# A two-layer transformer with mixtures of experts: the expert groups in one stretch, the shared tiles and the projection behind them

**Trace summary.** The page is one execution under the profiler, slowest core; times in us unless marked ns, Lnnn a source line. Parts: engine busy times, 40 slices in busy tenths (PEclk is TensorE's granted clock), DMA queues, the critical chain, the costliest instruction groups (busy, mean ns, idle before and its releaser), DMA issues.

```text
span 422.8 us, 8713 instructions
## 1 busy us (share of the span) xinstructions
PE 410.5 (97%) x2974; PEld 365.8 (87%) x2974; DVE 313.3 (74%) x924; ACT 249.6 (59%) x678; POOL 168.7 (40%) x290
## 2 busy tenths in 40 slices
PE   7999999999999999999999999999999999998993
PEld 6888879999999999999999999999998877565693
DVE  5867576777787888887877777746688997556586
ACT  3657641886868878786967689333224622365330
POOL 4530002655454555555554530101155304669510
PEclk9999999999999999999999999999999999999999
DMA  7950011601010101001000000000069921599474
GB/s 212 324 211 2 0 50 52 197 4 51 2 50 2 51 2 51 2 3 51 2 0 2 2 0 2 15 26 12 14 244 350 380 92 48 189 304 359 84 172 154
DMA packets 23787, 39.83 MB, mean 94 GB/s; under 512 B 2560, under 2 KB 19264, under 8 KB 22976
## 3 DMA queue, kind: packets, MB, share of 16 engines
q1 hardware_dynamic: 22352, 37.31, 26.0%
q0 software_dynamic: 1392, 1.97, 2.6%
HBM read 33.90 MB, written 5.37 MB: 93 GB/s over the span
## 4 chain that ended last, share of the span: by engine, by line
PE 86%; DVE 5%; DMA 4%; ACT 2%; issue 1%; SPq 1%; POOL 0%; DVEq 0%; POOLq 0%
PE bank L1000 21%; PE bank L1002 20%; PE bank L1001 20%; PE bank L1171 5%; PE bank L1183 3%; PE bank L1162 3%; PE bank L1416 2%; PE bank L1377 2%; PE bank L1213 2%; PE bank L1397 1%; DMA expert_rows<-arena,rank 1%; DMA arena<-expert_rows 1%; DMA arena<-in_L_attn_Wq 1%; PE bank L1321 1%; DVE X L1948 1%
## 5 line engine op out<-in xcount | busy, mean ns | idle before, releaser
L618 POOL TENSOR_TENSOR arena<-arena,rinv 128x384 f32<-128x384 f32 x64 | 53.0, 828 | 81.0 <-DVE rinv L1688 80.9
L1000 PE MATMUL bank<-XTl,WA 128*128 128x512 f32 (+1 forms) x126 | 52.0, 412 | 0.9 <-DVE arena L1557 0.8
L1002 PE MATMUL bank<-XTh,WA 128*128 128x512 f32 (+1 forms) x126 | 49.1, 390 | 0.0
L1001 PE MATMUL bank<-XTh,WA 128*128 128x512 f32 (+1 forms) x126 | 49.1, 389 | 0.0
L819 ACT ACTIVATE PT<-bank 128x256 fp32r<-128x256 f32 x64 | 24.5, 382 | 34.0 <-PE bank L1171 34.0
L1692 DVE TENSOR_TENSOR PT<-bank,PT 128x256 fp32r<-128x256 f32 x64 | 27.2, 425 | 18.8 <-ACT arena L820 18.8
L1000 PE MATMUL bank<-WA,XTh 128*128 128x256 f32 x128 | 38.3, 299 | 0.0
L609 POOL CAST Q<-arena 128x128 fp32r<-128x128 f32 x64 | 18.7, 292 | 47.0 <-PE bank L1002 47.0
L1001 PE MATMUL bank<-WA,XTl 128*128 128x256 f32 x128 | 35.7, 279 | 0.0
L1002 PE MATMUL bank<-WA,XTh 128*128 128x256 f32 x128 | 35.7, 279 | 0.0
L1680 DVE CUSTOM_DVE_ANT_0 arena<-bank,posm 128x128 f32<-128x128 f32 x64 | 18.1, 283 | 20.9 <-PE bank L1002 20.9
(11 more groups left out here) (347 smaller groups left out, 1421.4 us busy)
## 6 DMA issues: line engine op xcount, KB each, us to landing
arena<-in_experts_up SPq DMA_DIRECT2D x6, 1408.0 KB, 10.5
arena<-in_experts_down SPq DMA_DIRECT2D x6, 512.0 KB, 6.4
expert_rows<-arena SPq DMA_DIRECT2D x2, 1152.0 KB, 12.2
arena<-in_L_attn_Wk SPq DMA_DIRECT2D x8, 256.0 KB, 2.7
arena<-in_L_attn_Wv SPq DMA_DIRECT2D x8, 256.0 KB, 3.2
arena<-in_L_attn_Wo SPq DMA_DIRECT2D x1, 2048.0 KB, 8.3
arena<-expert_rows SPq DMA_DIRECT2D x8, 256.0 KB, 5.2
XT<-in_experts_up SPq DMA_DIRECT2D x2, 704.0 KB, 7.9
```

The costliest lines, as they stand in the source:

```text
L618: pool.tensor_tensor(pr, pr, r[:, :, None].to_broadcast([P, 3, P]), ALU.mult).then_inc(s_p, 1)
L1000: pe.matmul(dst, wh, xl, start=start, stop=False)
L1001: pe.matmul(dst, wl, xh, start=False, stop=False)
L1002: return pe.matmul(dst, wh, xh, start=False, stop=stop)
```

**Starting point.**

| | before |
|---|---|
| median of 3 runs | 423.88 us (423.75 to 424.15) |
| profiled execution, its own time | 424.48 us |
| its span in the trace | 422.8 us |
| TensorE busy with matrix products | 410.5 us (97%) |
| VectorE busy | 313.3 us (74%) |
| ScalarE busy | 249.6 us (59%) |
| GpSimd busy | 168.7 us (40%) |
| chain that ended last | TensorE 86%, VectorE 5%, DMA 4% |
| one load of a group's up weights | 1408 KB |
| one load of a group's down weights | 512 KB and 192 KB |

**Task.**

```python
def _L0_attn_ref(x, Wq, bq, Wk, bk, Wv, bv, Wo, bo):   # 16 heads of 128, causal
    ...
def _L0_ffn_ref(x, W, bias, rw1, rb1, rw2, rb2, A, B, gates):   # dense layer + 2 of 16 low-rank experts
    ...
def _L1_attn_ref(x, weight_qkv, weight_proj):
    ...
    scores = jnp.einsum('bhqd,bhkd->bhqk', q, k) * scale
    scores = jnp.where(causal, scores, jnp.float32(-jnp.inf))
    probs = jax.nn.softmax(scores, axis=-1)
    attn = jnp.einsum('bhqk,bhkd->bhqd', probs, v)
    attn = attn.transpose(2, 0, 1, 3).reshape(seq * batch, NUM_HEADS * HEAD_DIM)
    out = attn @ weight_proj.T
    ...
def _L1_ffn_ref(hidden_states, Wr, Wg, Wu, Wd, Wsg, Wsu, Wsd, Wse):
    E, K = (32, 4)
    F, FS = (176, 704)
    CAP = 32
    ...
    probs = jax.nn.softmax(x @ Wr, axis=-1)
    topw, topi = jax.lax.top_k(probs, K)
    topw = topw / jnp.sum(topw, axis=-1, keepdims=True)
    shared = silu(x @ Wsg) * (x @ Wsu) @ Wsd
    shared = shared * jax.nn.sigmoid(x @ Wse)
    ...
    g = silu(jnp.einsum('ech,ehf->ecf', xe, Wg))
    u = jnp.einsum('ech,ehf->ecf', xe, Wu)
    ye = jnp.einsum('ecf,efh->ech', g * u, Wd)
    y_pair = ye[sel, posc] * (w * valid)[:, None]
    out = shared.at[tok].add(y_pair)
    ...
x = L0_attn_x                                          # (4, 256, 256) float32
xn = _layernorm(x, axis=-1)
x = x + _L0_attn_ref(xn, ...) + _L0_ffn_ref(xn, ...)
xn = _layernorm(x, axis=-1)
x = x + _L1_attn_ref(xn, ...) + _L1_ffn_ref(xn, ...)
return x
```

**Patch.** EXPERT_STEPS gets another order: all ups, turns, downs and merges of the 8 groups follow each other closely; of the shared tiles only `sd` 0 stays among the ups, 1 and 2 come among the last downs and merges, and 3 to 7 behind the last down. The sync engine asks for the weights of groups 4 to 7 as up 4, up 5, down 4, up 6, down 5, up 7, down 6, down 7. The exponential of the last scores is taken earlier, followed by a one-column silu. The split of the projection's weights moves forward. GpSimd's share of the values is interleaved with the scatters in another way, and GpSimd now adds the rows of the second table to X; VectorE adds those of the first, tile by tile, each just ahead of that tile's final sum. In the first layer two preparations of low parts on VectorE are moved by some instructions, and in the second layer `g_low(1)`.

```diff
-EXPERT_STEPS = [("table", 0), ("shared", (8, 1))] + [("shared", (q, k)) for q in (9, 10) for k in range(2)]
-EXPERT_STEPS += [("slots", 0), ("shared", (11, 0)), ("shared", (11, 1)), ("slots", 1), ("sd", 0), ("up", 0), ("slots", 2), ("up", 1),
-                 ("turn", 0), ("slots", 3), ("up", 2), ("ranks", 0), ("down", 0), ("turn", 1), ("slots", 4), ("up", 3), ("merge", 0),
-                 ("down", 1), ("turn", 2), ("copy", 0), ("sd", 1), ("merge", 1), ("split", 0), ("weigh", 0), ("down", 2), ("turn", 3), ("copy", 1),
-                 ("split", 1), ("split", 2), ("sd", 2), ("merge", 2), ("split", 3), ("down", 3), ("up", 4), ("slots", 5), ("copy", 2), ("merge", 3),
-                 ("split", 4), ("sd", 3), ("split", 5), ("turn", 4), ("split", 6), ("copy", 3), ("up", 5), ("slots", 6), ("down", 4),
-                 ("sd", 4), ("mask", 0), ("values", 0), ("merge", 4), ("turn", 5), ("copy", 4), ("up", 6), ("slots", 7), ("values", 1), ("down", 5),
-                 ("values", 2), ("turn", 6), ("sd", 5), ("merge", 5), ("copy", 5), ("down", 6), ("up", 7), ("values", 3), ("merge", 6), ("copy", 6),
-                 ("sd", 6), ("turn", 7), ("ao", 0), ("down", 7), ("ao", 1), ("sd", 7), ("add", 7)]
+EXPERT_STEPS = [("table", 0), ("shared", (8, 1)), ("shared", (9, 0)), ("shared", (9, 1)), ("weigh", 0), ("shared", (10, 0)), ("shared", (10, 1)),
+                ("slots", 0), ("shared", (11, 0)), ("shared", (11, 1)), ("slots", 1)]
+EXPERT_STEPS += [("up", 0), ("slots", 2), ("up", 1), ("weighed", 0), ("turn", 0), ("slots", 3),
+                 ("up", 2), ("ranks", 0), ("down", 0), ("turn", 1), ("slots", 4), ("weighed", 1),
+                 ("up", 3), ("merge", 0), ("copy", 0), ("down", 1), ("split", 0), ("turn", 2), ("slots", 5),
+                 ("up", 4), ("merge", 1), ("copy", 1), ("down", 2), ("proj", 0), ("split", 1), ("turn", 3), ("slots", 6), ("mask", 0),
+                 ("up", 5), ("merge", 2), ("copy", 2), ("down", 3), ("split", 2), ("turn", 4), ("slots", 7), ("sd", 0), ("values", 0), ("split", 3),
+                 ("up", 6), ("merge", 3), ("copy", 3), ("down", 4), ("turn", 5), ("split", 4), ("values", 1),
+                 ("up", 7), ("merge", 4), ("copy", 4), ("down", 5), ("turn", 6), ("sd", 1), ("split", 5), ("values", 2),
+                 ("merge", 5), ("copy", 5), ("down", 6), ("turn", 7), ("sd", 2), ("split", 6), ("values", 3), ("merge", 6), ("copy", 6),
+                 ("down", 7), ("ao", 0), ("sd", 3), ("ao", 1), ("sd", 4), ("sd", 5), ("sd", 6), ("sd", 7), ("add", 7)]
...
-PV_STEPS = [("values", 0), ("values", 1), ("values", 2), ("scatter", 0), ("values", 3), ("scatter", 1), ("values", 4), ("scatter", 2),
-            ("values", 5)] + [("scatter", g) for g in range(3, LAST)]
+PV_STEPS = [("values", (0, 0)), ("values", (1, 0)), ("scatter", 0), ("values", (2, 0)), ("values", (2, 1)), ("scatter", 1),
+            ("values", (3, 0)), ("values", (3, 1)), ("scatter", 2), ("values", (4, 0)), ("values", (4, 1)), ("scatter", 3),
+            ("values", (4, 2)), ("scatter", 4), ("values", (5, 0)), ("values", (5, 1)), ("scatter", 5), ("values", (5, 2)), ("scatter", 6)]
...
-            for g in range(GR):
+            def load_up(g):
                 i = g % PLACES
-                if g == 2:
-
-                    sp.wait_ge(s_l2, NT)
-                    sp.wait_ge(s_qk, NT)
-                    sp.wait_ge(s_pe, 4)
                 if g >= PLACES:
                     sp.wait_ge(s_up, g - PLACES + 1)
                 m = EPG // len(WGU[i])
                 for h, part in enumerate(up_parts[i]):
                     sp.dma_start(part, a["experts_up"][g, :, m * h:m * h + m].rearrange("p e c n -> p (e c n)")).then_inc(s_ew[i], 16)
-                if g == 3:
-                    sp.wait_ge(s_pe, 5)
+
+            def load_down(g):
+                i = g % PLACES
                 if g >= PLACES:
                     sp.wait_ge(s_dn, g - PLACES + 1)
                 sp.dma_start(WD[i][:, :, 0].rearrange("p e n -> p (e n)"), a["experts_down"][g, 0:P]).then_inc(s_ed[i], 16)
                 sp.dma_start(WD[i][0:F1 - P, :, 1].rearrange("p e n -> p (e n)"), a["experts_down"][g, P:F1]).then_inc(s_ed[i], 16)
-                if g == 0:
-                    store_rows(NT - 2)
-                if g == 1:
-                    sp.wait_ge(s_yh, 2 * NT)
-                    sp.dma_start(SD[:, 0:FC - 1], a["L1_ffn_Wsd"][0:P * (FC - 1), :].rearrange("(m p) n -> p m n", p=P)).then_inc(s_sd, 16)
-                    sp.dma_start(SD[P - FT:P, FC - 1], a["L1_ffn_Wsd"][P * (FC - 1):FS, :]).then_inc(s_sd, 16)
-                    store_rows(NT - 1)
+
+            load_up(0)
+            load_down(0)
+            store_rows(NT - 2)
+            load_up(1)
+            load_down(1)
+            sp.wait_ge(s_yh, 2 * NT)
+            sp.dma_start(SD[:, 0:FC - 1], a["L1_ffn_Wsd"][0:P * (FC - 1), :].rearrange("(m p) n -> p m n", p=P)).then_inc(s_sd, 16)
+            sp.dma_start(SD[P - FT:P, FC - 1], a["L1_ffn_Wsd"][P * (FC - 1):FS, :]).then_inc(s_sd, 16)
+            store_rows(NT - 1)
+            sp.wait_ge(s_l2, NT)
+            sp.wait_ge(s_qk, NT)
+            sp.wait_ge(s_pe, 4)
+            load_up(2)
+            load_down(2)
+            load_up(3)
+            sp.wait_ge(s_pe, 5)
+            load_down(3)
+            load_up(4)
+            load_up(5)
+            load_down(4)
+            load_up(6)
+            load_down(5)
+            load_up(7)
+            load_down(6)
+            load_down(7)
...
-            def values(j):
+            def values(j, k):
                 pool.wait_ge(s_ap, 1)
-                for k in range(j // 2 + 1):
-                    p, v = value_operands(j, k)
-                    dst = AO[:, j] if k == 0 else pvt[:]
-                    pool.tensor_tensor(dst.rearrange("p (g r d) -> p g r d", g=G1, r=4), p, v, ALU.mult).then_inc(s_pv, 1)
+                p, v = value_operands(j, k)
+                dst = AO[:, j] if k == 0 else pvt[:]
+                pool.tensor_tensor(dst.rearrange("p (g r d) -> p g r d", g=G1, r=4), p, v, ALU.mult).then_inc(s_pv, 1)
+                chain[0] += 1
+                pool.wait_ge(s_pv, chain[0])
+                if k:
+                    pool.tensor_tensor(AO[:, j], AO[:, j], pvt[:], ALU.add).then_inc(s_pv, 1)
                     chain[0] += 1
                     pool.wait_ge(s_pv, chain[0])
-                    if k:
-                        pool.tensor_tensor(AO[:, j], AO[:, j], pvt[:], ALU.add).then_inc(s_pv, 1)
-                        chain[0] += 1
-                        pool.wait_ge(s_pv, chain[0])
 
...
             for what, n in PV_STEPS:
                 if what == "values":
-                    values(n)
+                    values(*n)
                 if what == "scatter":
                     scatter(n)
+            for j in range(NT):
+                pool.wait_ge(s_wq[j // 2], 32)
+                pool.wait_ge(s_x2, j + 1)
+                pool.tensor_tensor(X[:, j], YS[1][:, j], X[:, j], ALU.add).then_inc(s_pv, 1)
...
                 if what == "weigh":
                     act.wait_ge(s_am, 2)
                     nc.scalar.activation(SCp[1], SCp[1], ACT.Exp, scale=SCALE1).then_inc(s_ae, 1)
+                    nc.scalar.activation(silu_ready[:], ident[:, 0:1], ACT.Silu)
                 if what == "split" and n == 0:
                     act.wait_ge(s_sd, 32)
                     act.wait_ge(s_ps, 2)
                     act.wait_ge(s_gl, FC)
                     nc.scalar.activation(SDh[:], SD, ACT.Copy).then_inc(s_sdh, 1)
+                if what == "proj":
+                    nc.scalar.activation(PJh[:], projT[:], ACT.Copy).then_inc(s_pjh, 1)
                 if what == "split" and n >= 1:
                     act.wait_ge(s_sm, len(shared))
                     nc.scalar.activation(ACTh[:, n - 1], ACTT[n - 1][:, N // 2:N], ACT.Copy).then_inc(s_adh, 1)
@@ -986,8 +1010,6 @@
                 if what == "copy":
                     y_merged(n)
                 if what == "ao":
-                    if n == 0:
-                        nc.scalar.activation(PJh[:], projT[:], ACT.Copy).then_inc(s_pjh, 1)
...
-                w_low(g + 1, kvraw if g == 3 else wqraw(g + 1))
+                if g < 3:
+                    w_low(g + 1, wqraw(g + 1))
...
+                    if n == 25:
+                        weight_low(4, QWl[:, :, 0:QN - 1], stQ, QWh[:, :, 0:QN - 1])
+                    if n == 27:
+                        w_low(4, kvraw)
...
+                if j == NT - 1:
+                    g_low(1)
...
-            def add_rows(t, j):
-                dve.wait_ge((s_x, s_wq)[t][j // 2], 32)
-                step(nc.vector.tensor_tensor(X[:, j], YS[t][:, j], X[:, j], ALU.add))
+            def add_rows(j):
+                dve.wait_ge(s_x[j // 2], 32)
+                dve.wait_ge(s_pv, 18 + j + 1)
+                step(nc.vector.tensor_tensor(X[:, j], YS[0][:, j], X[:, j], ALU.add))
...
-                if what == "shared" and n == (11, 1):
```

(33 more changed lines are left out.)

**Forecast.** Two paths were taken to end together, TensorE's products and the scatter, reload and addition chain; after the change TensorE bounds. 3.5 + 1.3 - 2.5 + 0.5 = 2.8 us faster, 421.1 us; predicted 421.0 us, range 419.0 to 423.3 us.

**After the run.** Run time stayed within half a per cent, down by 0.29%.

| | before | after |
|---|---|---|
| median, 20 executions each, same chip | 424.25 us (423.60 to 425.03) | 422.99 us (420.81 to 424.74) |
| ratio after to before | | 0.9971, 95% interval 0.9960 to 0.9982 |
| profiled execution, its own time | 424.48 us | 423.0 us |
| its span in the trace | 422.8 us | 421.3 us |
| TensorE busy | 410.5 us | 412.8 us |

The change brings 0.29%, where 2.8 us, some 0.7%, was forecast. The executions of the changed kernel are spread over 3.9 us, those of the kernel before over 1.4 us. In both profiled executions the metric is 1.7 us longer than the span.

The account below looks back on a forecast made before the run.

Parts of the forecast that it names:

- The end: After TensorE's last product: one addition and one store follow, 3.1 us against 6.6 us, 3.5 us to gain.
- ScalarE's wait of 1.3 us: Expert stretch, 380 to 385 us: TensorE's idle time for late ScalarE should go, 1.3 us to gain.
- The weights: Late expert groups: last up weights land near 385 us, TensorE wants them near 382.5; 2.16 MB per group takes 6.2 us.
- What a wait costs: Dense expert stretch: 2.5 us added for TensorE's wait for the last up weights and smaller waits.
- The earlier stages: Stages ahead of the expert stretch: the moves there take off 0.5 us.
- The way to the other side: Expert stretch: TensorE waits at each late load and for ScalarE's copies, 7 us, kernel 425.6 us; chance of slower 0.07.

**Why the prediction was wrong.**

The forecast was 421.0 us, 0.7% faster; the kernel took 422.99 us, 0.29% faster than the 424.25 us of the kernel before.

**The main cause.** The whole gain comes from three small moves of weight preparations in earlier stages: alone, they took the kernel before from 424.15 to 422.28 us (ratio 0.9957), where the forecast gave them 0.5 us. The new order of the expert stretch with its loads and its end was forecast to bring 2.3 us and brought nothing that can be told from noise: alone it took 424.55 us against 424.29 us (ratio 1.0004, interval 0.9983 to 1.0025). What its shorter end (3.9 us) and a vanished wait of 1.3 us won, TensorE lost ahead of and behind the up products of expert group 7: it stood 2.9 us for their weights, and then ran at half its clock, for another 1.6 us. With shared tile 1 put just ahead of these products, nothing else changed, the kernel took 418.8 us, 1% less than with the change as it is.

**The end (right, too small).** Forecast: only one addition and one store would follow TensorE's last product, 3.1 us and not 6.6 us; no row is named for the 3.1. Measured: 2.7 us. GpSimd and VectorE add the table rows under the final tiles. The last scatter, that of group 6, was to start about 4 us earlier, near 396 us. It started 4.3 us earlier, but at 398.35 us: the forecast counted from 399.72 us, where the kernel before starts the scatter of group 5, and that of group 6 started at 402.69 us. The slip cost nothing, since TensorE's last product and not this path set the end.

**ScalarE's wait of 1.3 us (right).** It is gone from the stretch. That it went because the exponential was taken out of the stretch, as forecast, was not tested by itself.

**The weights (right in kind, somewhat small).** Forecast: the last up weights of an expert group land near 385 us, TensorE wants them near 382.5, 2.5 us for that and smaller waits. Measured: they landed at 384.5, TensorE was free at 381.6, a wait of 2.9 us and another of 0.3 us ahead of group 0. That 385 came so near is partly luck: from 361.5 us, all four groups at the forecast's 6.2 us each end at 386.3 us, and what is asked for up to the last up weights, 7.21 MB, ends at 382.1 us at 350 GB/s. In the trace the first `up` was through at 360.1 us, and the down weights of group 6 (512 KB), asked for 2.3 us after the last up weights, landed at 385.2 us, just behind them: loads that were asked for later shared the engines. The rate of 350 GB/s, read from a window of the kernel before, held: between 361 and 384 us the DMA engines moved 8.17 MB, 355 GB/s. The Trainium skill, "DMA: Bandwidth & Descriptors", section "Specifications", puts the limit of HBM for one core at about 358 GB/s. The mean of 355 lies near it, but the trace doesn't show it as a limit: from 365 to 370 us the engines moved 410 GB/s. With the loads in their old order the kernel with the new order of work waited 5.5 us for up weights and took 425.89 us, so the new order of the loads was worth 2.9 us and needed by the new order of the work.

**What a wait costs (the step that failed).** "I add 2.5 us for that and smaller waits": TensorE's wait for the last up weights was priced at its own length, and the slow products behind it at nothing, without a reason. Measured were 3.2 us of waits and 1.6 us for the clock. The granted clock was 0.50 (1.2 GHz) from 385 to 388 us, behind an idle time of TensorE from 381.6 to 384.5 us. Products thrown away, 12 of them, put into this wait kept the clock at 1.00 and made the kernel 1.8 us faster (421.23 us), with the weights landing no more than 0.5 us earlier; the same work, from the up products of group 7 to the next shared tile, took 3.39 us in place of 4.97 us. The Trainium skill, "TensorE: Matmul & The Clock Gate", section "Part 1: The HAM clock gate (the 'warmup' mystery)", says that a hardware monitor sets by how busy the array was whether all or half of the clock's pulses reach it, 2.4 or 1.2 GHz. The trace agrees: its windows show 1.00 and 0.50, and values between, as 0.81 from 388 to 389 us, only where the clock changes.

**The earlier stages (right in sign, forecast at less than a third of their size).** Forecast: 0.5 us. In the trace TensorE reaches the turn of the slot table 1.8 us earlier (349.64 against 351.40 us): two waits of 0.8 and 0.7 us, both shown by the profile of before, ended. By themselves the three moves brought 1.9 us. Here small waits on the bottleneck's own engine were worth their full length about 100 and 370 us ahead of the end; I discounted them without a reason.

The sum by the profiled executions: -1.8 (earlier stages) - 3.9 (end) - 1.3 (ScalarE) + 3.2 (weights) + 1.6 (clock) = -2.2 us; measured are -1.5 us (422.8 to 421.3). The remaining 0.7 us lie in no single row and stay open. The way to the other side that the forecast named, waits at each of the late loads and for ScalarE's copies in each group, 7 us in all, did not come about: TensorE waited at one of the late loads and not for ScalarE. The forecast for this sum was -0.5 - 3.5 - 1.3 + 2.5. It erred by more than one term: the earlier stages and the end gave 1.7 us more than forecast, and the waits, the clock and the rest took 3.0 us more.

**What to carry to other kernels.**

When filler work is moved out of a stretch that lives on transfers, compare for each transfer the time of its landing with the time at which the bottleneck wants it, and leave one piece of filler ahead of the latest: here one tile of 2.6 us moved ahead of five steps was worth 4.2 us. Where the trace shows the clock lower behind an idle time of TensorE, price that at more than its length (here 2.9 + 1.6 us). And before a large reordering is credited with a gain, run its small companions alone.

**What the runs showed of the hardware.**

The clock fell not in the idle time but behind it: in the changed kernel it was 1.00 in the idle windows from 382 to 384 us and 0.50 from 385 us, when TensorE was at work again, so that a look at the idle windows alone misses the cost. An idle time of 1.3 us, in the kernel before, and one of 0.5 us, with the thrown-away products, were followed by no fall; those of 2.7 to 2.9 us in the profiled executions were, all four of them: one in the changed kernel, one in it without the three small moves, and two (2.8 and 2.7 us) in it with the loads in their old order.

It doesn't fall alike in every execution. Of 20 executions of the changed kernel, three had a mean granted clock of 1.000 and spans of 419.1 to 419.8 us, twelve had 0.996 and 419.8 to 422.3 us, five had 0.992 and 422.5 to 423.0 us. Most of the kernel's spread of 3.9 us goes with this; with shared tile 1 or the thrown-away products in the wait, all four executions of either kernel had 1.000. The median of such a kernel is a mixture, and a single profile, here one of the twelve, shows one case of it. In 29 executions of the kernel before the mean clock (0.995 to 0.999) and the span (421.5 to 423.3 us) did not go together. Its profile shows why a mean below 1 can be harmless: the clock is low only behind TensorE's last product, with 0.56 from 421.0 to 422.8 us. With the three small moves alone the profiled execution had the same mean, 0.996, as the changed kernel's, and there too the low clock (0.50 from 419.0 to 420.9 us) stood behind the last product, at 414.6 us. So look where the low clock stands before it is priced; for the executions that were not profiled that is not known.
